# Reordered opening, late weights in seven portions, and a new static order, in a two-block gated transformer kernel

**Trace summary.** One profiled execution on the slowest core, in us unless ns is written; L12 is line 12 of the kernel. 1 busy time (PEld: TensorE's weight loads), 2 busy tenths in 40 slices (PEclk: granted clock), 3 DMA queues, 4 the chain that ended last, 5 costly groups with the idle time before them and its releaser, 6 DMA issues.

```text
span 843.7 us, 14193 instructions
## 1 busy us (share of the span) xinstructions
PE 703.4 (83%) x5797; PEld 325.8 (39%) x5799; DVE 507.3 (60%) x851; ACT 421.3 (50%) x576; POOL 61.4 (7%) x107
## 2 busy tenths in 40 slices
PE   4568578897878898978778998877799889899997
PEld 1334333333344433334444343334343325354443
DVE  5799823476898425769864165987633754732502
ACT  4117387563445773635557745365775545333200
POOL 3300100001110000110100001110000000000000
PEclk8759889999998999999999999999999999999999
DMA  5501711212131122211311213040122000000000
GB/s 125 160 21 46 240 40 46 78 32 79 54 96 35 40 60 57 63 54 48 96 36 41 77 40 108 12 118 10 42 60 64 21 25 18 0 1 0 13 0 13
DMA packets 32265, 45.77 MB, mean 54 GB/s; under 512 B 6832, under 2 KB 24240, under 8 KB 31946
## 3 DMA queue, kind: packets, MB, share of 16 engines
q1 hardware_dynamic: 27850, 33.43, 14.4%
q0 software_dynamic: 4352, 11.44, 4.6%
HBM read 12.37 MB, written 0.52 MB: 15 GB/s over the span
## 4 chain that ended last, share of the span: by engine, by line
PE 51%; DVE 25%; ACT 14%; issue 6%; DMA 3%; SPq 1%; ACTq 0%; another core or an unknown queue 0%; DVEq 0%
DVE mx L1683 14%; PE wide L1180 10%; ACT prob L1362 8%; PE wide L1290 7%; PE wide L929 4%; PE wide L1021 4%; PE wide L1298 3%; PE wide L1022 3%; PE wide L1120 3%; PE wide L957 2%; PE wide L1029 2%; PE wide L1199 2%; PE wide L972 1%; DMA od<-oa 1%; ACT ra L1326 1%
## 5 line engine op out<-in xcount | busy, mean ns | idle before, releaser
L1683 DVE TENSOR_REDUCE mx<-wide 128x2 f32<-128x768 f32 (+4 forms) x240 | 233.8, 1034 | 50.5 <-PE wide L1089 27.6
L1362 ACT ACTIVATE prob<-wide 128x1024 f32<-128x1024 f32 (+1 forms) x224 | 212.8, 1025 | 42.1 <-PE wide L1133 41.8
L1057 PE MATMUL wide<-kstack,qstack 64*128 64x512 bf16 (+3 forms) x512 | 69.1, 332 | 41.9 <-DVE mx L1683 19.8
L1120 PE MATMUL wide<-qstack,kstack 64*128 64x384 bf16 (+3 forms) x512 | 67.7, 340 | 28.2 <-DVE mx L1683 12.7
L1180 PE MATMUL wide<-prob,va 128*32 128x512 f32 (+3 forms) x1024 | 75.6, 435 | 6.7 <-ACT prob L1362 6.2
L957 PE MATMUL wide<-ident_bf 128*128 128x512 bf16 x301 | 75.2, 385 | 4.4 <-issue 4.4
L1366 ACT ACTIVATE oa<-wide 128x512 f32<-128x512 f32 x64 | 38.0, 598 | 59.7 <-PE wide L1180 59.7
L1334 ACT ACTIVATE mt<-wide 32x512 bf16<-32x512 f32 x32 | 18.6, 580 | 75.8 <-PE wide L1101 75.8
L1290 PE MATMUL wide<-qstack,wv_t 128*128 128x512 f32 x128 | 55.9, 593 | 0.6 <-DVE qstack L1821 0.6
L1690 DVE TENSOR_TENSOR on<-on,od 128x512 f32<-128x512 f32 x16 | 11.1, 691 | 75.0 <-ACT od L1374 70.5
L1180 PEld LDWEIGHTS wide<-prob,va 128*32 128x32 f32 x1024 | 31.7, 109 | 51.1 <-issue 35.8
(11 more groups left out here) (213 smaller groups left out, 995.9 us busy)
## 6 DMA issues: line engine op xcount, KB each, us to landing
qstack<-part SPq DMA_DIRECT2D x96, 128.0 KB, 2.5
kstack<-part POOLq DMA_DIRECT2D x48, 128.0 KB, 3.3
od<-oa SPq DMA_DIRECT2D x16, 256.0 KB, 2.5
on<-oa POOLq DMA_DIRECT2D x16, 256.0 KB, 2.7
w<-in_w SPq DMA_DIRECT2D x4, 832.0 KB, 4.8
wv_t<-in_wv SPq DMA_DIRECT2D x1, 2048.0 KB, 11.6
w<-in_w SPq DMA_DIRECT2D x4, 320.0 KB, 2.9
qstack<-cross_rows SPq DMA_DIRECT2D x10, 128.0 KB, 3.2
```

The costliest lines, as they stand in the source:

```text
L1057: pe.matmul(slot[:, o:o + keys], QST[b][r, i0 + k, t * P:(t + 1) * P], KST[b][r, i0 + k, 0:keys], start=(k == 0), stop=False, skip_group_c ...
L1120: pe.matmul(slot[:, o:o + L - kt * P], KST[b][r, i, kt * P:(kt + 1) * P], QST[b][r, i, kt * P:L], start=(c == 0), stop=False, skip_group_c ...
L1362: nc.scalar.activation(PR[0:rows, E.buffer(piece, l), :], W.at(piece, l)[0:rows, :], ACT.Exp, scale=SCALE).then_inc(W.free(piece, l), 1)
L1683: v.tensor_reduce(MX[b][:, p, t, :, i:i + n], banks.rearrange("p a (h k) -> p a h k", k=k), AX.X, ALU.max).then_inc(W.free(piece, l), 1)
```

**Timings so far.**

| What | Before |
|---|---|
| time, median of 3 runs (lowest to highest) | 850.02 us (846.04 to 853.38) |
| the profiled execution: its time, its span | 845.82 us, 843.7 us |
| TensorE (PE) busy | 703.4 us, 83% |
| VectorE (DVE) busy | 507.3 us, 60% |
| ScalarE (ACT) busy | 421.3 us, 50% |
| GpSimd (POOL) busy | 61.4 us, 7% |
| mean granted TensorE clock | 0.946 |

**Computes.**

```python
def decoder(x, memory, seg_ids, ...):                 # x: layernorm of the input
    for l in range(4):
        h = rmsnorm(x, n1[l])
        q, k, v = split(h @ Wqkv[l].T + bqkv[l], 3)   # 16 heads of 8
        q, k = rope(q), rope(k)
        x = x + merge(sdpa(q, k, v, causal_bias)) @ Wo[l].T + bo[l]
        h2 = rmsnorm(x, n2[l])
        kc, vc = split(memory @ Wkv_c[l].T, 2)
        x = x + merge(sdpa(h2 @ Wq_c[l].T, kc, vc, cross_bias)) @ Wo_c[l].T
        h3 = rmsnorm(x, n3[l])
        x = x + silu(h3 @ Wg[l].T) * (h3 @ Wu[l].T) @ Wd[l].T
    return rmsnorm(x, nf)

x = x + tanh(g_xattn[0]) * decoder(layernorm(x), ctx_1024, itok, ...)
x = x + tanh(g_ffn[0])   * fp8_dense(layernorm(x))              # 128 -> 128
x = x + tanh(g_xattn[1]) * two_way_cross_attention(layernorm(x), ctx_1024, ...)
x = x + tanh(g_ffn[1])   * top1_of_4_experts(layernorm(x), w_router, w_v, w_proj)
```

**Change tried.** In the opening, TensorE first multiplies zeros six times, waits for the first batch's input alone, and takes the variances before the row products; four and five further matmuls whose results are not used stand between them. VectorE centres first and then builds the choice matrices, and ScalarE takes the roots before it copies the rows. The first weights W1 are issued ahead of three other loads, and W3 goes from the opening to the place of "late". The late weights go out in seven portions (0.5 to 0.54 MB each), each behind the second row of maxima of one attention in layers 1 to 3. The W1 of the next layer is issued behind the next row of maxima. Filling matmuls ("warm") may now also stand ahead of norms and ropes of layer 0. All three offset tables, PERIOD and BEHIND are new, so the order of all pieces and their banks differ.

```diff
-PERIOD = 382.0
-BEHIND = 118.0
+PERIOD = 815.1
+BEHIND = 95.9
...
-    c2s=-1.4, cscores1=50.4, csmax0=269.7, csmax1=10.6, cvalues0=13.9, cvalues1=33.8, dense=-1.1, down=-11.7,
...
+    c2s=-2.1, cscores0=-37.0, cscores1=14.1, csmax0=278.9, csmax1=-36.3, cvalues0=14.5, cvalues1=-53.5,
...
-        c += [(("permute1", 0), [("pool", 0.85)], []), (("permute2", 0), [("pool", 0.45)], []),
+        c += [(("permute1", 0), [("pool", 0.85)], []), (("permute2", 0), [("pool", 0.45)], [("permute1", 0)]),
...
-        if at - since > WARM_GAP and (l is None or l or piece[0] not in ("norm", "rope", "vals", "smax", "kvc")):
+        if at - since > WARM_GAP and (l is None or l or piece[0] not in ("vals", "smax", "kvc")):
...
+def next_rows():
+
+    turn = order("sp")
+    return {next(u for u in turn[turn.index((("w1", 1), l)):] if u[0][0] == "mrow") for l in range(LAYERS)}
+
+
+W1_BEHIND = next_rows()
...
-        late = [(WX, "wx"), (WP, "wp"), (WV, "wv"), (KW, "kw")]
+        def quarter(tile, name, i):
+
+            return tile[:, i * 1024:(i + 1) * 1024], d[name][:, i * 1024:(i + 1) * 1024]
+
+        late = [[(KW[:, :], d["kw"]), (WX[:, :], d["wx"])]]
+        late += [[quarter(WP, "wp", i)] for i in range(2)] + [[quarter(WV, "wv", i)] for i in range(4)]
+        spots = [(l, b, n) for l in range(1, LAYERS) for b, n in ((0, 1), (0, 2), (1, 2))]
+        late = dict(zip(spots, late))
...
+            sp.dma_start(IDB[:, :], d["idb"]).then_inc(s_ident, 16)
             for b in range(1, B):
-                sp.dma_start(XO[b][:, :], d["x"][b]).then_inc(s_first, 16)
-            sp.dma_start(IDB[:, :], d["idb"]).then_inc(s_ident, 16)
+                sp.dma_start(XO[b][:, :], d["x"][b]).then_inc(s_other, 16)
+            sp.dma_start(W1[:, :], d["w1"][0]).then_inc(s_w1, 16)
             sp.dma_start(SEGC[:, :], d["segc"]).then_inc(s_segc, 16)
             sp.dma_start(VEC[:, :], d["vec"]).then_inc(s_tables, 16)
-            sp.dma_start(W1[:, :], d["w1"][0]).then_inc(s_w1, 16)
...
-            sp.dma_start(W3[:, :], d["w3"][0]).then_inc(s_w3, 16)
...
+                    if (piece, l) in W1_BEHIND and l < LAYERS - 1:
+                        for k in range(B):
+                            sp.wait_ge(W.free(("vals", k), l), W.read(("vals", k), l))
+                        sp.dma_start(W1[:, :], d["w1"][l + 1]).then_inc(s_w1, 16)
+                        sp.dma_start(BV[:, :], d["bv"][l + 1]).then_inc(s_w1, 16)
+                    if p == PORTIONS - 1:
+                        for tile, src in late.get((l, b, n), ()):
+                            sp.dma_start(tile, src).then_inc(s_late, 16)
...
                 elif s == "late" and l == 0:
-                    sp.wait_ge(s_mask, N_MASK)
-                    for tile, name in late:
-                        sp.dma_start(tile[:, :], d[name]).then_inc(s_late, 16)
+                    sp.dma_start(W3[:, :], d["w3"][0]).then_inc(s_w3, 16)
...
-            pe.wait_ge(s_first, N_FIRST)
...
+            def busy(u, n, lhsT, rhs):
+
+                for _ in range(n):
+                    pe.matmul(W.at(u, 0)[:, 0:512], lhsT, rhs, start=True, stop=True)
...
+            pe.wait_ge(s_zeros, 1)
+            busy(("rows", 0, 0), 6, QST[0][:, 0, 0:P], QST[0][:, 0, :])
+            pe.wait_ge(s_first, N_FIRST)
             for b in range(B):
+                if b:
+                    pe.wait_ge(s_other, N_OTHER)
                 general(("mean", b, 0), 0, ONESD[:, :], XO[b][:, :])
+            pe.wait_ge(s_ident, 16)
+            busy(("rows", 0, 0), 4, IDB[:, :], columns(NT))
+            for b in range(B):
+                pe.wait_ge(ln_sq[b], 1)
+                general(("var", b, 0), 0, ONESD[:, :], SQR[b][:, :])
             pe.wait_ge(s_choice, N_CHOICE)
...
-            for b in range(B):
-                pe.wait_ge(ln_sq[b], 1)
-                general(("var", b, 0), 0, ONESD[:, :], SQR[b][:, :])
+            busy(("mean", 0, 0), 5, IDB[:, :], columns(NT))
...
+            for b in range(B):
+                root(("var", b, 0), b, 0, 1, ln_rs[b])
             for i in range(2):
                 u = ("rows", 0, i)
...
-            for b in range(B):
-                root(("var", b, 0), b, 0, 1, ln_rs[b])
...
-            choose_rows()
             dve.wait_ge(s_first, N_FIRST)
             for b in range(B):
+                if b:
+                    dve.wait_ge(s_other, N_OTHER)
                 centre(b, 0, XO[b])
-            last_key_columns()
+            choose_rows()
             for b in range(B):
                 normed(b, 0, X[b], x_ready[b])
                 dve.wait_ge(x_ready[b], 1)
                 squares(b)
+            last_key_columns()
             dve.wait_ge(s_tables, N_TABLES)
```

More of the change, by code:

```diff
@@ L96 @@
-    router=-20.6, s1=19.9, s2=-4.9, s2c=-40.6, s2c0=31.7, scores0=78.8, scores1=-4.7, small=34.7, smax0=-102.0,
-    smax1=147.6, spread=64.5, vals=281.5, values0=16.8, values1=47.8, var=37.7, w1=-18.4, w2=0.3, w3=28.3,
-    xkc=-91.0, xqc=-9.6, xvc=81.2, xvs=-5.1)
-SECOND = dict(
[L100 to L107, removed]
@@ L108 @@
-OF_LAYER = dict(
[L109 to L124, removed]
@@ new lines @@
+    c2s=-2.1, cscores0=-37.0, cscores1=14.1, csmax0=278.9, csmax1=-36.3, cvalues0=14.5, cvalues1=-53.5,
+    dense=5.9, edown=508.7, ffn=-153.4, gate=-3.9, heads1=714.0, heads2=-2.3, high0=10.9, high1=-52.3,
+    high2=44.5, kchigh=46.8, kclow=4.9, kvc=-1.6, low0=-4.3, low1=13.5, low2=-35.4, masks=423.0, mean=-107.6,
+    moe=170.8, mrow10=-11.6, mrow11=5.1, mrow20=-6.7, mrow21=-10.8, nf=26.0, norm1=22.5, norm2=-6.6, norm3=20.2,
+    oproj=-0.8, out=61.5, p1t=-1.5, p2t=5.1, permute1=-31.7, qc=-38.5, rope0=3.4, rope1=1.1, s1=-9.1, s2=-52.9,
@@ new lines @@
+    s2c=25.7, s2c0=18.6, scores0=72.2, scores1=7.4, small=-28.2, smax0=-14.1, smax1=119.5, spread=69.6,
+    vals=138.8, values0=6.6, values1=-1.8, var=-54.0, w1=-27.6, w2=-65.1, w3=35.5, xkc=-38.6, xks=6.9, xqc=2.1,
+    xqs=22.0, xvc=3.6, xvs=-4.5)
+SECOND = dict(
+    cscores0=16.0, cscores1=8.8, csmax0=-1.1, csmax1=2.5, cvalues0=11.7, cvalues1=11.6, down=3.2, edown=52.5,
+    fill=9.2, gate=65.8, heads1=31.0, high0=5.6, high1=49.2, high2=20.1, kchigh=-47.6, kclow=-49.1, kvc=26.1,
+    low0=-117.5, low1=-8.2, low2=-93.6, masks=-11.4, moe=14.0, mrow10=-24.0, mrow11=35.2, mrow20=-37.3,
+    mrow21=45.2, nf=6.2, norm1=4.7, norm2=-3.7, norm3=-2.7, ocproj=-30.4, oproj=16.3, out=-21.0, p2t=-4.7,
+    permute1=-44.3, permute2=-19.2, qc=8.9, rope0=-34.9, rope1=-3.2, router=-2.6, s2=11.2, s2c=58.1, s2c0=7.5,
+    scores0=434.1, scores1=253.4, small=-58.8, smax0=37.1, smax1=74.2, vals=-18.7, values0=-2.7, values1=-14.3,
+    var=6.9, w1=-19.9, w3=17.2, xkc=11.3, xks=37.3, xqc=-4.6, xqs=86.7, xvc=181.7, xvs=50.3)
@@ new lines @@
+OF_LAYER = dict(
+    cscores0=(-15.2,36.0,-18.6,0.0), cscores1=(-0.8,7.5,0.0,10.1), csmax0=(0.0,48.7,5.4,-8.5),
+    csmax1=(40.9,35.4,36.5,51.5), cvalues0=(9.6,7.8,-47.5,-41.6), cvalues1=(0.6,14.8,6.0,-8.2),
+    down=(0.0,0.0,42.9,0.0), ffn=(3.8,-0.8,0.0,71.3), fill=(-16.5,-14.9,14.0,1.9), heads1=(0.0,-13.3,-10.8,0.0),
+    heads2=(9.0,-33.8,21.6,15.0), high0=(16.8,-7.5,-36.8,-0.5), high1=(1.8,10.0,0.0,11.6),
+    high2=(22.4,0.0,-9.9,-139.6), kchigh=(0.0,-1.3,0.0,-39.4), kclow=(-22.5,-12.9,-1.2,65.1),
+    kvc=(12.6,16.3,-3.4,25.3), late=(-42.4,38.7,0.6,-59.6), low0=(9.7,11.1,-17.6,-6.9),
+    low1=(24.3,19.2,0.0,-75.8), low2=(63.8,16.4,49.9,-1.3), masks=(-62.6,102.4,0.0,-39.4),
+    mrow10=(-38.6,0.0,44.0,-36.8), mrow11=(-18.2,-23.5,0.0,-47.9), mrow20=(20.7,38.4,-18.9,28.7),
+    mrow21=(0.0,-1.9,2.8,0.0), norm1=(-7.9,-10.8,5.1,-14.6), norm2=(79.7,22.2,-30.6,5.0),
+    norm3=(28.0,10.5,8.6,-25.0), ocproj=(-10.6,4.8,0.0,-56.4), oproj=(-4.5,-18.1,23.7,0.0),
+    permute1=(-21.3,12.0,-1.8,-35.1), permute2=(8.2,42.2,0.0,31.3), qc=(-22.5,10.5,1.1,-0.9),
+    rope0=(0.0,2.0,-33.9,10.2), rope1=(0.0,-55.9,-51.0,54.4), scores0=(-32.8,-27.6,-24.4,43.0),
+    scores1=(-19.0,89.8,16.4,70.3), smax0=(0.0,7.9,-12.6,-10.8), smax1=(-48.5,58.6,-6.0,0.0),
+    vals=(-85.6,0.0,-12.2,-18.9), values0=(267.8,48.7,-62.2,32.6), values1=(-5.3,12.0,78.2,26.1),
+    w1=(-2.7,-43.7,-2.1,8.1), w2=(32.7,0.0,0.0,0.0), w3=(43.4,34.1,0.0,4.1))
@@ L679, in me @@
             return PART[b][e // PARTS][:, e % PARTS, :]
-        s_first, s_segs, s_eps = sem("x_loaded"), sem("segments_loaded"), sem("eps_set")
+        s_first, s_other, s_segs, s_eps = sem("x_loaded"), sem("x_other_loaded"), sem("segments_loaded"), sem("eps_set")
         s_tables, s_halves = sem("tables_loaded"), sem("halves_loaded")
@@ L743, in ctx_b @@
             return CTX[:, b * S:(b + 1) * S]
-        late = [(WX, "wx"), (WP, "wp"), (WV, "wv"), (KW, "kw")]
+        def quarter(tile, name, i):
[4 more added lines that the diff above has]
+        late = dict(zip(spots, late))
         N_ZEROS = 2 * B + 3
-        N_FIRST, N_TABLES, N_HALVES = 16 * (B + 1), 16 * (1 + len(PERMUTED)), 16 * (len(TRIANGLES) + 2)
```

(15 more changed lines are left out.)

**Outcome.** Change in run time: -2.5%.

The kernel with the change takes 830.2 us (median of 4 runs, 824.75 to 834.39), the kernel before 849.78 us (median of 4, 846.04 to 853.38). The ratio of the runs is 0.975, with a 95% interval of 0.9716 to 0.9783: 2.5% faster, 21 us on the scale of 850 us (the two medians by themselves give 0.977). The profiled execution of after took 831.61 us, with a span of 829.5 us.

A forecast was written before the change was run, and what follows sets the result against it. The prediction took TensorE to bound the steady stages, with the change acting in the opening and around 80 to 130 us, where it is less busy. Its terms, 4 + 6 + 5 = 15 us, gave about 835 us, range 820 to 848.

The forecast's parts named there:

- the opening: Start of the kernel: roots ahead of rows take some 5 us off the first root's path, weights load earlier; counted 4 us.
- the portions: Late weights, around 80 to 130 us: 7 us back from the wait behind the burst, less 1 for delayed small transfers.
- the order: New order of all pieces: no row prices it, idle time of the other stages is small; allowed 5 us.
- The way to the other side: Middle layers: wide and narrow work meet badly, costing some 20 us, ending near 860; slower by over 1% given 0.08.

**Why the prediction was right in sum and wrong in two of its three parts.**

Main cause: the new static order of the pieces. Put alone into the kernel before, with the swap of two weight copies on GpSimd and the rule for filling matmuls that belong to it, it took the time to 0.9831 of before (0.9797 to 0.9865), 14.4 us on 849.78. Taking it out of the changed kernel, again with both, brought 0.975 back to 0.9921. The late weights in portions gave 8.4 us alone (0.9901), and the new opening alone nothing that can be told from none (0.9987). All together gave 0.975, or 21 us; the single gains add up to 1.69 + 0.99 + 0.13 = 2.81%, a little more than the 2.50% measured.

The prediction counted 4 us for the opening, 6 for the portions and 5 for the order, 15 us in all. That its sum came within 5 us of the measured time (835 against 830.2) is in part luck: alone, the opening gave less than its term and the order nearly three times its term.

- **The new order was put at 5 us, because no row priced it and the idle time of the other stages is small. This is the step that failed most.** It is about a third of the 14.4 us that the order gave alone. The steady layers indeed gave nothing that the traces show: from the first to the last down projection the five kernels with the new order took 538.3 to 539.6 us, and the five with the old one 537.1 to 543.0. The gain that is placed lies at the two ends. In layer 0 the order alone cut the stretch from the first maximum to the first down projection from 129.1 to 124.5 us. Behind the decoder it cut 135.9 to 133.0 us, and giving only the pieces there their old urgencies back in the changed kernel brought 135.1 in the trace, with a time that can't be told from that of the changed kernel (0.9778 against 0.975, overlapping intervals).
- What the order does in layer 0 shows first at the first exponentials. In the trace before, VectorE splits three of the four sets of queries and keys of the two batches into parts ahead of the first maximum, and then reduces 13 times before it splits the first maxima (`mpart`) that ScalarE waits for:

```profile
40.96 0.69 DVE part L1664
41.65 13.64 DVE mx L1683 x13
55.30 0.10 DVE mpart L1611
```

- After the change the reductions begin with two sets split, the maxima are split at 48.95 us, after 11 reductions, and the other two sets come later, between the reductions; the first of them:

```profile
54.93 0.34 DVE part L1683
55.29 0.69 DVE rb L1685
55.98 0.87 DVE mx L1714
56.85 0.34 DVE part L1693
57.22 0.69 DVE part L1695
```

- From the first reduction to the first exponential it is 21.0 us before, and 17.5 us both after the change and with the order alone. So of the 7.7 us by which ScalarE's exponentials start earlier after the change, 3.5 go with the order and 4.2 with the earlier first maximum. ScalarE's first exponentials before, with the order alone, and after:

```profile
62.68 3.90 ACT L1362 ACTIVATE prob<-wide 128x1024 f32<-128x1024 f32 x4 [2.84 <-PE wide L1133]
59.22 7.55 ACT L1360 ACTIVATE prob<-wide 128x1024 f32<-128x1024 f32 x8 [2.40 <-PE wide L1131]
54.96 7.55 ACT L1391 ACTIVATE prob<-wide 128x1024 f32<-128x1024 f32 x8 [2.40 <-PE wide L1162]
```

- Busy times from 42 to 80 us (PE, PEld, DVE, ACT, POOL, then TensorE's clock, DMA share, GB/s) before, with the order alone, and after:

```profile
42.00:80.00 38.00, 28.99 (x346) 15.21 (x340) 36.98 (x50) 14.59 (x19) 2.64 (x6) 0.67 0.14 37
42.00:80.00 38.00, 28.91 (x362) 15.42 (x360) 36.56 (x50) 14.46 (x17) 3.79 (x7) 0.70 0.24 54
42.00:80.00 38.00, 30.14 (x389) 16.05 (x389) 37.41 (x51) 19.80 (x23) 3.77 (x7) 0.75 0.27 77
```

- VectorE is equally full in all three. After the change ScalarE is busy 19.80 us there instead of 14.59, so the gain is overlap, not less work on the full engine. With the order alone ScalarE has done no more by 80 us than before (14.46 us), though it started 3.5 us earlier. Its gain shows behind 80 us: TensorE is busy 38.36 us of the 50 up to 130, instead of 34.63. That the earlier first exponentials make the 4.6 us of layer 0 is therefore likely, but not shown.
- **The late weights were put at 7 us less 1, in net 6.** The mechanism was right: the burst held the first denominators for 12.4 us, and the portions hold none longer than 5.8. The size was close, and seems to depend on the order: alone, in the old order, the portions gave 8.4 us (7.0 of it in layer 0), and in the new one 4.1 us (0.975 against 0.9798 with the burst put back, intervals that overlap; 4.4 us in layer 0 of the traces). The Trainium skill, page "DMA: Bandwidth & Descriptors", section "Queues, rings and completion order", says that each DMA engine takes the descriptors of a ring in their order; the 12.4 us of a 256 KB transfer behind the burst on the same queue agree with that. The transfer of the numerators, from GpSimd's queue, took 8.5 us beside the burst (its median after the change is 2.7), so that queue was no escape.
- **The opening was put at 4 us, and the first maximum did come 4.1 us earlier, but for a reason that the prediction had only in part.** It took some 5 us off the path of the first root; that root came 2.8 us earlier (11.00 us against 13.82). It read the 2.21 us ahead of the first projection as a wait for the permuted first weights, which was right, and took their earlier load for the remedy, which was wrong. These weights (W1) are permuted by a copy on GpSimd. In the kernel before, that copy stood behind the copy for another set of weights (W2), which waited for its load until 21.65 us. With W1's copy first it ran at 8.66 us even where W1 was still issued in its old place, so the earlier load was not what was missing. With the new opening alone the first projection still started at 23.27 us (23.22 before). In the changed kernel with the old order it started at 23.36 us; swapping there the two copies and nothing else took it to 19.49 us, and the first maximum from 42.1 to 38.3 us. The one line of the diff that does this, a dependence of one copy on the other, was not weighed in the prediction. Nor was the place of W3, which the change moves out of the opening: with the new order and the old opening the first maximum came at 41.7 us with W3 in its old place and at 39.5 with it moved, and the new opening then brought it to 37.5. What the six multiplications of zeros ahead of the first mean give by themselves was not tried. The Trainium skill, page "TensorE: Matmul & The Clock Gate", section "Architectural detail", says that each GpSimd core works strictly first in, first out; GpSimd's 13.19 us of waiting in the trace before, with W1's copy behind it, agrees.
- **The way to the other side, a new order that costs 20 us in the middle layers, did not come:** the middle stretch took 539.5 us after and 537.1 before, within the 537.1 to 543.0 of the kernels with the old order.
- Left open: where most of the order's 14.4 us lie. The traces place 4.6 us in layer 0 and 2.9 behind the decoder, less 2.6 lost ahead of and between them: 4.9 us between the two spans (843.7 and 838.8). One execution of each kernel was traced, and these two were not typical: that of before (845.82 us) was 7.3 us under the median of the runs beside which the order alone was measured (853.16), and that of the order alone (840.88) 2.3 above its own median (838.59).
- The granted clock goes with the order in part: the medians of the kernels with the new order lie at 0.9465 to 0.9575, those with the old one at 0.937 to 0.943. It is not the whole gain. Eleven executions of the kernel before had a mean granted clock of 0.943 to 0.947, and they took 845.8 to 855.4 us; the three of the order alone in that range took 836.5 to 840.9. How much of the rest the clock gives, and whether the order earns it, was not tried.

**What to carry to other kernels.**

Where an engine's queue is filled from a plan, look in the profile for a short instruction that stands behind one with a long wait for a load: here 0.65 us of copying held the whole opening for 4 us, and the new opening, which loads its input earlier, changed nothing that can be told from none while the copy stood there. A large load in one piece is paid by the smaller transfers behind it (12.4 us for one of 256 KB here, where 2.5 is the median), so split it and put the portions where no small transfer is due soon. And do not price a new order by the idle time of the steady stages alone: here the part of its gain that the traces place lies at the two ends, so look there for when the second engine gets its first work.

**What was not expected of the hardware.**

The granted clock of TensorE stayed at the lower of its two levels (1.2 GHz) from 42 to 60 us although the engine was busy most of that time: 12.02 of 18 us before, and 13.71 after the change, both at 0.50. The window of after:

```profile
42.00:60.00 18.00, 13.71 (x136) 6.84 (x134) 17.73 (x28) 6.90 (x8) 3.12 (x6) 0.50 0.13 37
```

In the middle layers the same order of work on the engines met different clocks in different executions. Between 500 and 600 us the trace before has 0.97, and that of the changed kernel with the old order 0.90, with nearly the same busy time (before first):

```profile
500.00:600.00 100.00, 81.50 (x843) 40.98 (x842) 80.96 (x124) 52.93 (x69) 10.90 (x20) 0.97 0.21 59
500.00:600.00 100.00, 82.59 (x801) 41.23 (x801) 77.16 (x115) 51.59 (x67) 10.91 (x20) 0.90 0.23 66
```

Their middle stretches differ by 5.9 us (537.1 and 543.0). The two kernels also load the late weights and the next W1 at different times in these layers, so that the clock makes the whole difference is not shown. But one traced execution of each kernel can't place a gain of that size there.
